# Five PSUM banks for scores and two spare ones, in place of six and one

**Trace summary.** The page is one execution under the profiler, slowest core; times in us unless marked ns, Lnnn a source line. Parts: engine busy times, 40 slices in busy tenths (PEclk is TensorE's granted clock), DMA queues, the critical chain, the costliest instruction groups (busy, mean ns, idle before and its releaser), DMA issues.

```text
span 451.9 us, 13089 instructions
## 1 busy us (share of the span) xinstructions
PE 396.9 (88%) x4094; PEld 234.0 (52%) x4094; DVE 321.2 (71%) x1039; ACT 332.8 (74%) x1173; POOL 212.7 (47%) x419
## 2 busy tenths in 40 slices
PE   3788999999999999999999999999989866879970
PEld 2364645564556454645554555455545534657850
DVE  4498768787879787978796888587887984353320
ACT  2277979798979897989798879787877872648730
POOL 5071561457164625553465346421722182377773
PEclk9999999999999999999999999999999999699995
DMA  7801220233022301231213120302020003567620
GB/s 256 269 24 43 62 62 27 57 86 94 2 62 77 94 26 42 71 94 46 47 46 94 46 46 9 86 0 46 25 71 1 2 24 89 146 223 229 201 91 25
DMA packets 41166, 34.37 MB, mean 76 GB/s; under 512 B 19718, under 2 KB 37263, under 8 KB 41136
## 3 DMA queue, kind: packets, MB, share of 16 engines
q1 hardware_dynamic: 36016, 24.10, 19.7%
q0 software_dynamic: 3456, 8.60, 5.3%
q10 hardware_dynamic: 1664, 1.32, 0.9%
HBM read 17.00 MB, written 10.57 MB: 61 GB/s over the span
## 4 chain that ended last, share of the span: by engine, by line
PE 55%; ACT 13%; DVE 13%; issue 7%; DMA 3%; SPq 3%; POOL 3%; ACTq 0%; POOLq 0%; DVEq 0%
PE scores_ps L831 16%; ACT probs L1145 10%; DVE neg_max L1418 9%; PE attn_ps L868 7%; PE misc_ps L723 6%; PE misc_ps L755 6%; PE misc_ps L742 6%; PE attn_ps L1084 3%; PE scores_ps L1084 3%; PE scores_ps L847 2%; PE misc_ps L678 2%; DMA wk<-in_L_xattn_w_k 1%; SPq L439 1%; POOL out_x L658 1%; PE scores_ps L723 1%
## 5 line engine op out<-in xcount | busy, mean ns | idle before, releaser
L1145 ACT ACTIVATE probs<-scores_ps,neg_max 128x192 f32<-128x192 f32 (+7 forms) x512 | 250.9, 509 | 50.8 <-DVE neg_max L1418 46.1
L1418 DVE TENSOR_REDUCE neg_max<-scores_ps 128x1 f32<-128x192 f32 (+7 forms) x512 | 207.3, 443 | 61.8 <-PE scores_ps L847 61.1
L831 PE MATMUL scores_ps<-queriesT,keys 32*128 32x512 f32 (+7 forms) x1024 | 104.5, 446 | 10.0 <-ACT probs L1145 9.0
L1145 ACT ACTIVATION_READ_ACCUMULATOR probs<-scores_ps,neg_max 128x1 f32 x512 | 108.7, 212 | 0.0
L581 POOL TENSOR_TENSOR z_parted<-head_half,z_inv 128x16 f32<-128x16 f32 (+1 forms) x80 | 17.0, 213 | 164.0 <-DVE z_inv L1425 163.4
L868 PE MATMUL attn_ps<-probs,v_scaled 128*32 128x512 f32 (+7 forms) x1024 | 80.6, 423 | 4.5 <-POOL v_scaled L597 4.5
L831 PEld LDWEIGHTS scores_ps<-queriesT,keys 32*128 32x128 f32 x1024 | 48.0, 183 | 50.0 <-ACT probs L1145 42.5
L597 POOL TENSOR_TENSOR v_scaled<-v_rows,z_parted 128x128 f32<-128x128 f32 x128 | 49.7, 404 | 16.3 <-POOL z_parted L581 14.0
L658 POOL DMA_INDIRECT out_x<-probs x39 | 38.0, 975 | 19.7 <-DVE probs L1698 10.3
L571 POOL DMA_INDIRECT regions<-x_rows,dest x32 | 31.8, 995 | 8.5 <-issue 8.5
L847 PEld LDWEIGHTS scores_ps<-causal_bf,mask_rows 32*128 32x128 bf16 x640 | 23.5, 93 | 23.1 <-issue 12.8
(11 more groups left out here) (180 smaller groups left out, 471.0 us busy)
## 6 DMA issues: line engine op xcount, KB each, us to landing
probs<-regions SPq DMA_DIRECT2D x39, 130.0 KB, 2.5
ctx_in<-in_ctx SPq DMA_DIRECT2D x8, 512.0 KB, 3.5
x_ring<-in_x SPq DMA_DIRECT2D x7, 512.0 KB, 3.9
keys<-stage SPq DMA_DIRECT2D x112, 32.0 KB, 2.1
queriesT<-stage SPq DMA_DIRECT2D x14, 256.0 KB, 2.4
expert_rows<-in_L_ffn_expert_w SPq DMA_DIRECT2D x1, 2048.0 KB, 13.5
out_x<-probs POOLq DMA_INDIRECT x39, 2.5
regions<-padding ACTq DMA_DIRECT2D x4, 130.0 KB
```

Of the source, the lines that this page charges most:

```text
L831: product = nc.tensor.matmul(score_columns(tiles[g] + m, queries(kb)), keys[h][rows, kb].rearrange("p s k -> p (s k)"), queriesT[h][rows, ...
L1145: nc.scalar.activation(probs[:, slot, g, 0:L], score_columns(n, L), ACT.Exp, bias=neg_max[:, slot, g:g + 1], accum_out=z_sum[:, slot, g:g ...
L1418: nc.vector.tensor_reduce(neg_max[:, blk % RING, g:g + 1], score_columns(n, queries(KEY_BLOCKS[blk % NKB])), AX_X, ALU.max, negate=True).t ...
```

**Timings so far.**

| what | value |
|---|---|
| time, median of three (lowest to highest) | 453.91 us (452.49 to 455.14) |
| the profiled execution | 453.7 us, span 451.9 us, mean granted TensorE clock 0.975 |
| busy over the span: PE, DVE, ACT, POOL | 396.9, 321.2, 332.8, 212.7 us |
| busy from 205 to 260 us: PE, DVE, ACT, POOL | 53.13, 45.40, 46.83, 25.73 us, clock 1.00 |
| PE's waits from 150 to 350 us ahead of line 742 for the copy of the logits | 1.7 us in all, 4 times |
| busy from 370 to 452 us: PE, DVE, ACT, POOL | 57.30, 28.52, 35.02, 47.45 us |

**Task.**

```python
q, k, v = layernorm(x) @ w_q + b_q, ctx @ w_k + b_k, ctx @ w_v + b_v      # 16 heads
score = where(causal, q @ k.T / sqrt(16), -inf)
attn = softmax(score, axis=-2)                                           # over queries
x = x + tanh(g_xattn) * ((attn @ v) @ w_o + b_o)
h = layernorm(x)
e = argmax(h @ gate_w.T)                                                 # 1 of 8 experts
x = x + tanh(g_ffn) * (h + expert_w[e] @ h)
```

**Change tried.** The units of scores go by turns through banks 0 to 4, always five. Bank 5 becomes a second spare bank, and the pieces of layer work are divided between `misc_ps` and it by a table. The waits ahead of each piece are moved to the copy that frees its new bank. The order of the work on every engine stays the same.

```diff
@@ -95,7 +95,7 @@
 
 
 
-    CYCLES = 6, 6, 5, 6, 6, 6, 5
+    CYCLES = (5,) * 8
     UNIT_BANK = [at for cycle in CYCLES for at in range(cycle)]
     assert len(UNIT_BANK) == BATCH_ROUNDS * PAIRS
 
@@ -329,7 +329,10 @@
                 return (misc_ps, attn_ps)[i if kind == "xhat" else 1 - i][:]
             if isinstance(c, int) and c == B - 1 and kind in ("y", "x1T", "gate", "logits", "rank"):
                 return scores_ps[:, 4 + i]
-            return misc_ps[:]
+
+            other = {"xhat": i, "ctx": 1, "y": 0, "x1T": i, "gate": 0, "logits": 0, "rank": 0, "v": 1,
+                     "proj": (1, 0, 1, 0)[i]}[kind]
+            return (misc_ps[:], scores_ps[:, 5])[other]
 
 
         def gate_out(c):
@@ -683,25 +686,21 @@
                 if k == 0:
                     pe.wait_ge(ctx_loaded, 16 * (c + 1))
                 if not (isinstance(c, int) and c == 0):
-                    if k == 0 and first:
-                        pe.wait_ge(gateT_copied, 1)
-                    elif k == 0:
-                        pe.wait_ge(proj_staged[Q0], c + 1)
-                    elif first:
+                    if k == 0:
+                        pe.wait_ge(xhatT_copied[1], c + 1)
+                    else:
                         pe.wait_ge(ctxT_copied[0], c + 1)
-                    else:
-                        pe.wait_ge(y_added[0], c - 1)
                 transposes(bank("ctx", k, c), ctx_in, k).then_inc(ctxT_filled[k], 1)
 
             def transpose_xhat(c, k, first=False):
                 pe.wait_ge(xhat_ready, c + 1)
                 if not (isinstance(c, int) and c == 0):
-                    if k == 1:
-                        pe.wait_ge(xhatT_copied[0], c + 1)
-                    elif first:
+                    if k == 0 and first:
                         pe.wait_ge(v_copied[1], c)
-                    else:
+                    elif k == 0:
                         pe.wait_ge(proj_staged[Q1], c)
+                    elif not first:
+                        pe.wait_ge(proj_staged[K1], c)
                 transposes(bank("xhat", k, c), xhat, k).then_inc(xhatT_filled[k], 1)
 
             def project(c, j, first=False):
@@ -711,14 +710,12 @@
                 for i in range(KD):
                     pe.wait_ge(ctxT_copied[i] if a == "k" else xhatT_copied[i], c + 1)
                 if not (isinstance(c, int) and c == 0):
-                    if j == K0 and not first:
-                        pe.wait_ge(y_added[1], c - 1)
-                    if j == K1 and first:
+                    if j == K1:
                         pe.wait_ge(v_copied[1], c + 1)
-                    if j == K1 and not first:
+                    if j == Q1 and first:
+                        pe.wait_ge(gateT_copied, 1)
+                    if j == Q1 and not first:
                         pe.wait_ge(rank_read, c - 1)
-                    if j == Q1:
-                        pe.wait_ge(proj_staged[K1], c + 1)
                 for k in range(KD):
                     last = nc.tensor.matmul(bank("proj", j, c), w[:, k, P * m:P * (m + 1)], src[:, k, :],
                                             start=(k == 0), stop=(k == KD - 1))
@@ -729,12 +726,8 @@
                 if not (isinstance(c, int) and c == 0):
                     if i == 0 and first:
                         pe.wait_ge(proj_staged[K0], c + 1)
-                    if i == 0 and not first:
-                        pe.wait_ge(logitsT_copied, c - 1)
-                    if i == 1 and first:
+                    if i == 1:
                         pe.wait_ge(v_copied[0], c + 1)
-                    if i == 1 and not first:
-                        pe.wait_ge(logits_read, c - 1)
                 for kb in range(4):
                     keys = slice(KB * (4 * i + kb), KB * (4 * i + kb + 1))
                     for k in range(KD):
@@ -919,13 +912,12 @@
                 project_v(1, 1, True)
 
                 scores(0, 8, True)
-                pe.wait_ge(v_copied[1], 2)
                 times_v(0, 6)
                 project(1, K1, True)
 
                 scores(0, 9, True)
                 times_v(0, 7)
-                project(1, Q1)
+                project(1, Q1, True)
 
             def iteration(b):
                 c, f = b + 1, b - 1
@@ -941,13 +933,13 @@
                 scores(b, 2, False)
                 transpose_ctx(c, 0)
                 times_v(b, 0)
-                pe.wait_ge(ctxT_copied[0], c + 1)
+                pe.wait_ge(proj_staged[Q0], c + 1)
                 project_out(f, 0)
 
                 scores(b, 3, False)
                 transpose_ctx(c, 1)
                 times_v(b, 1)
-                pe.wait_ge(ctxT_copied[1], c + 1)
+                pe.wait_ge(y_added[0], f + 1)
                 project_out(f, 1)
 
                 scores(b, 4, False)
@@ -955,10 +947,9 @@
                 project(c, K0)
 
                 scores(b, 5, False)
-                pe.wait_ge(proj_staged[K0], c + 1)
                 transpose_x1(f, 0)
                 times_v(b, 3)
-                pe.wait_ge(x1T_copied[0], f + 1)
+                pe.wait_ge(proj_staged[K0], c + 1)
                 transpose_x1(f, 1)
 
                 scores(b, 6, False)
@@ -967,13 +958,11 @@
                 project_v(c, 0)
 
                 scores(b, 7, False)
-                pe.wait_ge(v_copied[0], c + 1)
                 logits(f)
                 times_v(b, 5)
                 project_v(c, 1)
 
                 scores(b, 8, False)
-                pe.wait_ge(v_copied[1], c + 1)
                 ranks(f)
                 times_v(b, 6)
                 project(c, K1)
```

**Effect.** The edit cost 11.2% of the run time.

The changed kernel takes 503.26 us (median of four, 502.02 to 504.6) against 454.52 us: 1.112 times the time, 95% interval 1.107 to 1.117. The prediction had the side right (slower) and the size wrong: 473 us, at most 487.

What follows compares the result with a forecast made beforehand. The prediction took TensorE to bound the loop. Six iterations at 3.3 + 0.5 - 0.9 = 2.9 us, plus 2 us for the first and last, gave 19 us more: 473 us, range 460 to 487.

Steps and rivals of the forecast that it cites:

- TensorE bounds the loop and has no slack: In the loop, TensorE sets the time, busy 53.13 of 55 us against ScalarE's 46.83, so added waits are nearly all on the path.
- Three rounds that were already held (1, 2 and 6): Rounds already starting at the release wait for the third unit, not the second: 0.94 + 1.44 + 0.94 = 3.3 us an iteration.
- The other rounds get 0.5 us together: In rounds 3, 4 and 7 to 9 TensorE arrives nearly as late as the new release; once pushed back, 0.5 us for all.
- The second spare bank gives 0.9 us an iteration: Spare-bank waits at the projections of queries and keys and of values go: (2.6 + 1.7) / 4.6 = 0.9 us saved an iteration.
- Six loop iterations at 2.9 us: Net loss in each of six loop iterations: 3.3 + 0.5 - 0.9 = 2.9 us.
- 2 us for the first and last sequences: Allowance of 2 us together outside the six loop iterations, where fewer of the staging copies are in the way.
- The strongest other side, that ScalarE catches up in each hold: Scores waits mostly absorbed, 0.9 us of spare-bank waits saved over seven iterations, about 448 us; faster by over 0.5% had chance 0.07.

**Why the prediction had the side right and the size wrong.**

Main cause: one bank fewer for scores. With five score banks alone, and the layer work still in a single spare bank, the kernel took 502.1 us, the same as the changed kernel's 503.3 within the intervals, against 453.8 before. A round of scores (four units, one to a bank) is now released by the exponentials of the third unit of the round before, not of the second. Release, scores, maximum and exponentials form a closed round trip, and in six of the ten rounds it has become longer than TensorE's own work.

- **TensorE bounds the loop and has no slack.** Right before the change. After it, TensorE visibly waits for exponentials in rounds 1, 2, 3, 6 and 7: in the stretch from 150 to 350 us those waits grew from 5.3 to 13.7 us. In one iteration its idle time grew by only 1.9 of the 5.9 us added; the rest of the holding shows as busy time, of score matmuls that no longer run at once (12.75 to 16.86 us an iteration, at the same clock).
- **Three rounds that were already held (1, 2 and 6) get 0.94 + 1.44 + 0.94 = 3.3 us longer.** Right: they added 0.97, 1.45 and 0.51 us, and a wait of 0.41 us for the copy of the logits is gone from the last, so the holds come to 3.3 us.
- **The other rounds get 0.5 us together, since TensorE arrives nearly as late as the new release and has been pushed back.** This is the step that failed. Rounds 3, 7, 8 and 9 added 0.83, 1.38, 0.66 and 0.10 us, 3.0 us. No working stands behind the 0.5, and two things speak against it. In the trace before, the third unit of the preceding round is done 0.75, 0.86, 0.64 and 0.67 us after the scores of rounds 3, 7, 8 and 9 begin, which is not nearly as late. And the push-back closes these gaps only if the exponentials stay where they were. They do not, as a held round starts its own maxima and exponentials late: from the release of round 6 to its first exponential 2.2 us pass, to the end of its third unit 5.5 us, in the kernel before and in the changed one alike, while TensorE, in the changed kernel, comes to the next scores after 4.2 us. So one held round holds the next, where with six banks the second unit was done in time (0.05 us before round 7 began).
- **The second spare bank gives 0.9 us an iteration.** Wrong: the waits for the spare bank did go, but nothing was gained. With five score banks an iteration at full clock takes 49.73 us with one spare bank and 49.74 with two, and rounds 6 and 7 take 11.60 us in both; the 0.41 us wait for the copy of the logits only moves to the next wait for a release. It was a saving on an engine that had stopped setting the time.
- **Six loop iterations at 2.9 us.** The added 5.90 us, in the one iteration that kept the full clock, make 35.4 us where 17.4 were forecast. Not foreseen at all: 4.2 us of a clock that fell to 0.62 to 0.67 behind the longest waits (0.42 and 1.00 us in round 2) in five iterations. With a matmul put into the second of them the clock stayed at 1.00 in all six, and they took 4.7 us less, which leaves 34.9 us added.
- **2 us for the first and last sequences.** Too little: 4.6 us ahead of the loop and 6.5 us behind its end, the latter with a mean granted clock of 0.86 in place of 0.91. These were not taken apart further; that the same holds recur there is read from their waits and was not tried.
- **The strongest other side, that ScalarE catches up in each hold.** It did not happen, because ScalarE idles in the hold: it waits for the maxima of the round being held, 96.5 us in all against 46.1 before.

Two runs show that the round trip is the right account and not a fixed price. With three copies of ScalarE moved from ahead of the release to behind it, and nothing else, the kernel took 491.4 us; round 2 became 1.06 us shorter, and the two copies that left the trip ahead of it had taken 1.04. With four score banks the kernel took 598.5 us (one run) and 62.0 us an iteration, 60.0 at full clock: 37.3 us in which ScalarE works and 22.7 in which it idles, most of that in waits of 2.1 to 2.3 us for the first maximum of a round. Left open: six score banks together with two spare ones would need a ninth bank and were not tried.

**What to carry to other kernels.**

When banks are taken from a ring of buffers, write down the round trip: from the release of a buffer through every engine to the next release, with all that the in-order engines do in between, and compare it with the bottleneck engine's own work per turn. Both can be read from the trace before the change. Where the trip becomes the longer one, the loss recurs turn by turn, also where there is no wait yet, and savings on the old bottleneck disappear. Do not look for the loss in idle time alone: here two thirds of it showed as busy time of TensorE. Work that nobody waits for urgently belongs behind the release on the engine that gives it.

**What the runs showed of the hardware that was not expected.**

The granted clock fell behind two short waits, of 0.42 and 1.00 us: in the changed kernel TensorE was busy for 0.92 of the 2.35 us that end with the release of round 2 at 230.35 us, and the 4.55 us after it ran at a mean clock of 0.62 (0.50 from 231 to 234 us, the lower of the two levels 2.4 and 1.2 GHz). The same pair of waits left the clock at 1.00 in one of the six loop iterations, so here it fell behind such waits often, not always. A matmul whose result nobody reads, put into the longer wait, kept it at 1.00 in all six.
